# Three banks for turned states, two decay buffers, and a selective scan whose last fold moves to the next chunk

## What was changed

The PSUM banks become two for dA and three for hB, used in turn (`k % 2`, `g % 3`). The fold of a state stands five steps after its scan instead of four, and the last state's turn and its folds, which stood as a block at the end of an iteration, are spread over the first steps of the next one; acc has two buffers for that. The transposes of acc and the sum yT move from steps 0 to 3 to steps 6 to 13, and ScalarE makes z * Dp ahead of the sum. The products of the projections and of the FFN's gate and up are issued as single matmuls at steps of their own (`due`), those of the output and down products in pairs. The steps in STEPS are new. The loop instruction over the middle iterations is gone: all 18 are written out. A table of ones is filled on the chip instead of loaded. Phase 2 is untouched.

```diff
 STEPS = dict(
-    pe_xT=(0, 2), pe_gate_in=(3, 5, 7, 10, 12, 14, 15, 17), pe_bc=(20, 21), pe_dt=(24, 25, 27, 28, 30, 31, 35, 36), pe_bcT=40,
-    pe_out=(17, 21, 23, 24), pe_x1T=(32, 33), pe_gate_up=(37, 39, 43, 45, 47, 48, 50, 51, 52, 54, 56, 58), pe_down=(3, 9, 10, 12, 14, 16, 18, 19),
-    pe_xlT=(33, 38), pe_logits=41, pe_counts=53, act_ss=23, act_xn=40, act_hT=(2, 4), act_gate=(5, 8, 13, 17), act_bc=25, act_dt=(26, 29, 32, 37),
-    act_e=(31, 39), act_rounded=(36, 43), act_ln=46, act_c_tok=40, act_p_ss=27, act_x1n=30, act_hnT=(34, 35), act_ffn_gate=(38, 45, 46, 51, 54, 58),
-    act_row=25, act_xlT=(33, 39), act_probs=52, act_base=63, dve_z=(5, 9, 13, 18), dve_x1=(23, 24), dve_gate=(38, 44, 46, 50, 53, 57),
-    dve_gate_up=(39, 45, 49, 51, 54, 63), dve_row=(12, 18), dve_r_stats=19, dve_r_aggr=19, dve_logits=44, dve_choice=50, dve_slot=61,
-    pool_lost=(42, 44), pool_sum=(53, 55), pool_dt=(56, 61), pool_u=(62, 63), pool_x1x=37, pool_scatter=63, pool_a_rsqrt=31, pool_p_rsqrt=33,
-    pool_r_rsqrt=28, pool_b_rsqrt=34, act_first_fold=6, act_save=3, act_fold=9, pool_merge=0, pool_add=15,
+    pe_xT=(1, 7), pe_gate_in=(9, 9, 10, 10, 12, 12, 15, 15, 18, 18, 19, 21, 21, 21, 23, 23), pe_bc=(24, 24, 24, 24),
+    pe_dt=(26, 26, 26, 26, 28, 28, 28, 28, 31, 31, 32, 33, 36, 36, 37, 37), pe_bcT=43, pe_out=(15, 16, 16, 20, 20, 23, 23, 24), pe_x1T=(30, 35),
+    pe_gate_up=(37, 37, 39, 39, 39, 41, 47, 47, 49, 50, 50, 50, 50, 50, 50, 51, 55, 57, 59, 60, 60, 60, 61, 63),
+    pe_down=(0, 0, 0, 0, 2, 2, 2, 2, 4, 4, 5, 5), pe_xlT=(35, 39), pe_logits=47, pe_counts=50, act_ss=25, act_xn=58, act_hT=(5, 9),
+    act_gate=(11, 13, 18, 23), act_bc=26, act_dt=(28, 31, 34, 38), act_e=(34, 40), act_rounded=(37, 42), act_ln=47, act_c_tok=43, act_p_ss=26,
+    act_x1n=28, act_hnT=(35, 36), act_ffn_gate=(37, 41, 47, 51, 57, 61), act_row=31, act_xlT=(34, 40), act_probs=49, act_base=61,
+    dve_z=(10, 15, 20, 23), dve_x1=(22, 24), dve_gate=(38, 46, 48, 50, 56, 60), dve_gate_up=(39, 47, 49, 51, 58, 61), dve_row=(4, 6), dve_r_stats=9,
+    dve_r_aggr=16, dve_logits=47, dve_choice=49, dve_slot=55, pool_lost=(46, 48), pool_sum=(52, 57), pool_dt=(56, 58), pool_u=(57, 63), pool_x1x=41,
+    pool_scatter=63, pool_a_rsqrt=35, pool_p_rsqrt=32, pool_r_rsqrt=28, pool_b_rsqrt=31, act_first_fold=6, act_save=1, pe_acc=(6, 8, 10, 13),
+    dve_yT=(8, 9, 10, 12), act_zdp=(1, 4, 5, 10), act_fold=9, pool_merge=11, pool_add=15, dve_fold=5,
...
-            acc = sb("acc", [P, NT, DI])
+            acc_ring = [sb(f"acc{i}", [P, NT - 1, DI]) for i in range(2)]
+            acc_last = sb("acc_last", [P, DI])
+
+            def acc(par, t):
+
+                return acc_ring[par][:, t, :] if t < NT - 1 else acc_last[:, :]
...
-            dA = [bank(f"dA{i}") for i in range(3)]
-            hB = [bank(f"hB{i}") for i in range(2)]
+            dA = [bank(f"dA{i}") for i in range(2)]
+            hB = [bank(f"hB{i}") for i in range(3)]
...
-            def iterations(eng, iteration):
-
-
-                for i in range(-2, 2):
+            def iterations(iteration):
+
+
+                for i in range(-2, NCH + 2):
                     iteration(i, i % 2)
-                if NCH > 4:
-                    with eng.Fori(0, (NCH - 4) // 2) as k:
-                        iteration(k * 2 + 2, 0)
-                        iteration(k * 2 + 3, 1)
-                for i in range(NCH - 2, NCH + 2):
-                    iteration(i, i % 2)
 
             at = STEPS
 
+            def due(key, k):
+
+                return [j for j, step in enumerate(at[key]) if step == k]
...
-                return 1 if k == NS * DB - 1 else k % 3
+                return k % 2
+
+            def hB_bank(n, t):
+                g = n * NT + t
+                return 1 if g == NS * NT - 1 else g % 3
+
+            def hB_before(n, t):
+
+                g = n * NT + t
+                for j in range(g - 1, g - 6, -1):
+                    if hB_bank(*divmod(j % (NS * NT), NT)) == hB_bank(n, t):
+                        return j
...
+                            if k == at["act_save"]:
+                                save(i - 1, NS - 1)
...
-                            act.wait_ge(p_free[0], p_count(0, i, "acc2"))
-                            act.wait_ge(p_free[1], p_count(1, i, "acc3"))
+                            act.wait_ge(s["z_scaled"], 4 * (i - 1) + DB)
...
+                    if k in at["act_zdp"]:
+                        d = at["act_zdp"].index(k)
+                        if d == 0 and on("project", i - 1):
+                            act.wait_ge(s["dt_ready"], 2 * i + 2)
+                        act.activation(yT[:, d, :], z[1 - par][:, d, :], ACT.Copy, scale=dp_s[:, d:d + 1]).then_inc(s["z_scaled"], 1)
...
-                        dve.scalar_tensor_tensor(out=acc[:, t, :], in0=hB[t % 2][:, :], scalar=c_tok[par][:, t, n:n + 1], in1=acc[:, t, :],
+                        dve.scalar_tensor_tensor(out=acc(par, t), in0=hB[hB_bank(n, t)][:, :], scalar=c_tok[par][:, t, n:n + 1], in1=acc(par, t),
                                                  op0=ALU.mult, op1=ALU.add).then_inc(s["dve_folded"], 1)
...
-                            if n > 1:
-                                fold(n - 1, db)
+                            if k >= at["dve_fold"]:
+                                fold(i, par, *divmod(k - at["dve_fold"], NT))
+                        if on("feed", i) and k < at["dve_fold"]:
+                            fold(i - 1, 1 - par, *divmod(NS * DB - at["dve_fold"] + k, NT))
...
-                    if on("scan", i):
-                        for t in range(NT):
-                            fold(NS - 1, t)
...
-                    if k < DB:
-
-                        if k == 0 and on("project", i - 1):
-                            dve.wait_ge(s["dt_ready"], 2 * i + 2)
-                        dve.wait_ge(p_ready[k % 2], p_count(k % 2, i, f"acc{k}"))
-                        dve.scalar_tensor_tensor(out=yT[:, k, :], in0=z[1 - par][:, k, :], scalar=dp_s[:, k:k + 1],
-                                                 in1=pB[k % 2][:, :], op0=ALU.mult, op1=ALU.add).then_inc(p_free[k % 2], 1)
+                    if k in at["dve_yT"]:
+                        d = at["dve_yT"].index(k)
+                        dve.wait_ge(s["z_scaled"], 4 * c + d + 1)
+                        dve.wait_ge(p_ready[d % 2], p_count(d % 2, i, f"acc{d}"))
+                        dve.tensor_tensor(yT[:, d, :], pB[d % 2][:, :], yT[:, d, :], ALU.add).then_inc(p_free[d % 2], 1)
...
-                    def turn(n, t):
+                    def turn(i, n, t):
 
                         if t == 0:
                             pe.wait_ge(s["scan_done"], 64 * i + 4 * n + 4)
-                        if n > 0 or t > 1:
-                            left = (n, t - 2) if t > 1 else (n - 1, t + 2)
+                        g = hB_before(n, t)
+                        left, c = divmod(g % (NS * NT), NT), i if g >= 0 else i - 1
+                        if g >= 0 or on("scan", c):
                             if left in ON_ACT:
-                                pe.wait_ge(s["act_folded"], folds_by_act(i, *left))
+                                pe.wait_ge(s["act_folded"], folds_by_act(c, *left))
                             else:
-                                pe.wait_ge(s["dve_folded"], folds_by_dve(i, *left))
-                        elif some(v := i * len(ON_DVE)):
-                            pe.wait_ge(s["dve_folded"], v)
-                        transposes(hB[t % 2], [h[n % 2][:, db, t * P:(t + 1) * P] for db in range(DB)], s["ht_ready"])
+                                pe.wait_ge(s["dve_folded"], folds_by_dve(c, *left))
+                        transposes(hB[hB_bank(n, t)], [h[n % 2][:, db, t * P:(t + 1) * P] for db in range(DB)], s["ht_ready"])
 
                     if first(i, -1):
                         head()
                         return
                     for k in range(NS * DB):
                         if on("feed", i):
-                            feed(i, k)
+                            feed(i, par, k)
                         if on("project", i):
                             project(i, 1 - par, k)
                         if on("route", i):
                             route(i, k)
                         if on("scan", i) and k >= DB:
-                            turn(k // DB - 1, k % DB)
-                    if on("scan", i):
-                        for t in range(NT):
-                            turn(NS - 1, t)
+                            turn(i, k // DB - 1, k % DB)
+                        if on("feed", i) and k < DB:
+                            turn(i - 1, NS - 1, k)
...
-                    if k in at["pe_gate_in"]:
-                        d, kind = divmod(at["pe_gate_in"].index(k), 2)
+                    for n in due("pe_gate_in", k):
+                        (d, kind), j = divmod(n // 2, 2), n % 2
                         name, w = (("gate", w_gate_s), ("in", w_in_s))[kind]
```

(133 more changed lines are left out.)

15 lines of the change are left out of this document (6 added, 9 removed).

## What the kernel has to compute

```python
# block: d_inner 512, 16 states, FFN width 704
h = rmsnorm(x, norm1_w)
z = (h @ in_proj_w.T) * sigmoid(h @ gate_proj_w.T)
dt = softplus(z @ dt_w.T + dt_b);  Bm, Cm = split(z @ x_proj_w.T)        # 16 each
A = -exp(A_log)
# for every channel d and state n, along the tokens l:
#   s[l,d,n] = exp(dt[l,d] * A[d,n]) * s[l-1,d,n] + dt[l,d] * z[l,d] * Bm[l,n]
y = einsum('bldn,bln->bld', s, Cm) + z * Dp
x1 = x + y @ out_proj_w.T
hn = rmsnorm(x1, ffn_norm_w)
block = x1 + (silu(hn @ ffn_gate_w.T) * (hn @ ffn_up_w.T)) @ ffn_down_w.T
x = layernorm(x + block)
# experts: 8, capacity 1024 tokens each, hidden 1024
e = argmax(softmax(x @ wg));  pos = place of the token in its expert;  keep = pos < 1024
out = (relu(x @ w1[e] + b1[e]) @ w2[e] + b2[e]) * gate * keep
return layernorm(x + out)
```

## Where the time went without the edit

| what | value |
|---|---|
| median of the timed runs | 2819.09 us |
| profiled execution, its own time | 2833.25 us |
| its span | 2831.4 us |
| TensorE busy | 2344.7 us (83%) |
| VectorE busy | 2311.4 us (82%) |
| GpSimd busy | 2093.5 us (74%) |
| ScalarE busy | 1627.1 us (57%) |
| scans, one each of 1024 | 1273 ns |
| folds on VectorE, one each of 768 | 732 ns |
| mean granted clock of TensorE | 0.903 |

### One profiled run, no edit

How to read it: one execution, slowest core, us unless ns; L and a number is a source line. 1 busy time by engine, 2 the same in 40 slices (tenths; PEclk the granted TensorE clock), 3 DMA queues, 4 the chain that set the end, 5 groups by cost and what they waited for, 6 DMA issues and landing times. The chain is left out here.

```text
span 2831.4 us, 39542 instructions
## 1 busy us (share of the span) xinstructions
PE 2344.7 (83%) x10912; PEld 1562.2 (55%) x10912; DVE 2311.4 (82%) x3154; ACT 1627.1 (57%) x2956; POOL 2093.5 (74%) x1719
## 2 busy tenths in 40 slices
PE   5758797979797979797979797979796766999997
PEld 2445454646464546454645464545464543888886
DVE  2889999898989998999899989999999952466564
ACT  4657575757575757575757575757574521555442
POOL 0888979897989798979897979797989931122232
PEclk8869898989898989898989898989898887999998
DMA  7111102020202020202020202020101010323220
GB/s 230 53 36 40 52 24 68 24 69 24 67 24 69 23 68 24 69 24 68 24 69 24 68 24 69 24 68 24 60 23 60 16 52 28 109 66 104 76 77 31
DMA packets 84918, 152.19 MB, mean 54 GB/s; under 512 B 8876, under 2 KB 60402, under 8 KB 84672
## 3 DMA queue, kind: packets, MB, share of 16 engines
q1 hardware_dynamic: 78528, 132.83, 14.9%
q0 software_dynamic: 6144, 16.56, 1.6%
HBM read 115.38 MB, written 34.34 MB: 53 GB/s over the span
## 5 line engine op out<-in xcount | busy, mean ns | idle before, releaser
L373 POOL TENSOR_TENSOR ub<-u,b_all 128x512 f32<-128x512 f32 x1024 | 1283.7, 1277 | 174.7 <-DVE h L764 135.4
L764 DVE TENSOR_TENSOR_SCAN h<-dA,carry,ub 128x512 f32<-128x512 f32 x1024 | 1293.2, 1273 | 57.1 <-POOL ub L373 34.0
L535 ACT ACTIVATE dA<-dt,A 128x512 f32<-128x512 f32 x1024 | 695.9, 689 | 558.5 <-DVE h L764 536.1
L886 PE MATMUL hB<-cst,h 128*128 128x128 f32 x4096 | 678.4, 303 | 265.7 <-DVE h L764 195.3
L886 PEld LDWEIGHTS hB<-cst,h 128*128 128x128 f32 x4096 | 522.5, 155 | 609.6 <-issue 363.6
L741 DVE SCALAR_TENSOR_TENSOR acc<-hB,c_tok,acc 128x512 f32<-128x512 f32 x768 | 562.0, 732 | 106.9 <-PE hB L886 101.4
L1324 POOL DMA_INDIRECT out<-y,rows x64 | 73.3, 1145 | 273.7 <-DVE y L1288 259.1
L892 PE MATMUL aB<-z,w_dt_s 128*128 128x512 f32 x480 | 230.3, 602 | 16.9 <-ACT u L616 14.6
L413 POOL TENSOR_TENSOR part<-part,staged 128x512 f32<-128x512 f32 x176 | 224.7, 1277 | 0.8 <-ACT staged L566 0.6
L892 PE MATMUL pB<-hnT,w_fg_s 128*128 128x512 f32 (+1 forms) x384 | 203.1, 655 | 1.9 <-ACT hnT L659 1.8
L892 PE MATMUL pB<-w_fd_s,gu 128*128 128x256 f32 (+1 forms) x768 | 202.2, 394 | 0.9 <-DVE work L793 0.8
(11 more groups left out here) (188 smaller groups left out, 3647.6 us busy)
## 6 DMA issues: line engine op xcount, KB each, us to landing
b_all<-b_scratch SPq DMA_DIRECT2D x128, 512.0 KB, 4.6
b_all<-in_w SPq DMA_DIRECT2D x16, 1024.0 KB, 8.0
slots_dram<-row SPq DMA_DIRECT2D x16, 520.0 KB, 8.5
rows<-slots_dram SPq DMA_DIRECT2D x16, 520.0 KB, 3.7
xa<-in_x SPq DMA_DIRECT2D x16, 512.0 KB, 3.8
xp<-in_x SPq DMA_DIRECT2D x16, 512.0 KB, 6.9
out<-xlT SPq DMA_DIRECT2D x16, 512.0 KB, 3.3
w_dt_s<-in_w_dt SPq DMA_DIRECT2D x1, 1024.0 KB, 7.7
```

The lines of the kernel that those rows point to most:

```text
L373: pool.tensor_tensor(ub[n % 2][:, d, :], u[par][:, d, :], b_all[:, n % 8, :], ALU.mult).then_inc(s["ub_ready"], 1)
L535: act.activation(dA[dA_bank(k)][:, :], dt[par][:, db, :], ACT.Exp, scale=A[:, db, n:n + 1]).then_inc(s["da_ready"], 1)
L764: dve.tensor_tensor_scan(h[n % 2][:, db, :], dA[dA_bank(k)][:, :], ub[n % 2][:, db, :], carry[:, k:k + 1], ALU.mult, ALU.add).then_inc(s[" ...
L886: last = pe.matmul(to[:, k * rows:(k + 1) * rows], tile, ident[0:rows, 0:rows], start=True, stop=True, is_transpose=True)
```

## Forecast, written ahead of the run

VectorE, busy 128.6 of 142.3 us a chunk in phase 1, was taken as the bound. Gains of 8.5 us less 1 and 2 us gave 5.5 us in 16 chunks, 88 us: 2730 us, range 2680 to 2790 us.

## Measured

The edit saved 2.4% of the run time.

The kernel after the change took 2752.39 us (median, 2748.14 to 2759.27), the kernel before 2820.56 us beside it. The ratio is 0.9764 with a 95% interval of 0.9747 to 0.9781: 2.4% faster, 68 us.

The account below looks back on a forecast made before the run.

Parts of the forecast that it names:

- VectorE sets the time, and its idle time is what can be gained: Phase 1: VectorE is busy 128.6 of 142.3 us a chunk; taking from its 13.7 us idle shortens the chunk.
- 6 of the 7.3 us of waits for turned states go: Phase 1 chunk: of 7.3 us in which VectorE's folds wait for a state turned by TensorE, 6 us go.
- 1 of 1.2 us of scans waiting for a turn: Phase 1 chunk: of 1.2 us in which scans wait for a turn to release the state buffer, 1 us goes.
- 0.5 of 1.5 us for z: Phase 1 chunk: of 1.5 us in which VectorE's z waits for a projection, 0.5 us goes.
- three things side by side: Fold five scans after its state, third bank for turns, products as single matmuls or pairs: together they attack VectorE's waits for TensorE.
- About 1 us more where the iterations meet: Between iterations: the last turn and folds no longer stand as one block, a gain of about 1 us a chunk.
- The wait for GpSimd's first product stays at 1.7 us and may grow by 1 us: Phase 1 chunk: VectorE's 1.7 us wait stays, and may grow 1 us as VectorE comes to it earlier.
- Two decay buffers cost 2 us a chunk of scan waits, from the logarithm and its table loads: ScalarE, only one decay ahead, is held 4.5 us by logarithm and two table loads; new scan waits 2 us a chunk.
- strongest way to a slower kernel: Every ScalarE burst stops the scan with two decay buffers: 10 us a chunk, 2859 us; slower by over 0.5% had 0.07.
- Writing the loop out changes nothing: Loop over the middle iterations: writing it out was put at nothing that counts.

## Review

### Why the prediction was right, and where it was wrong

The prediction gave 2730 us in a range of 2680 to 2790 us and 0.87 for faster. Measured were 2752.39 us against 2820.56 us. Direction and range held; of the predicted 88 us, 68 came.

The main cause: VectorE, which is busy for 128.5 of 141.5 us in a chunk before and for 126.9 of 137.1 us after, waited less for TensorE, 3.9 us a chunk instead of 9.7 us. In the new step table that takes three parts together. With the last state's turn and folds put back as a block at the end of the iteration, the kernel took 2853.41 us; with only two banks in use for turned states, 2917.11 us; with three banks and the fold four steps behind the scan, 2848.64 us (the last two against 2760.95 us for the same kernel with both; in these three, one tanh of ScalarE stands two steps later, which by itself made no difference that can be told). VectorE's waits for TensorE were then 8.4, 12.6 and 14.4 us a chunk. Each put back alone loses more than the 68 us that were gained. These undone parts don't add up, as the step table was laid out for all of them.

**VectorE sets the time, and its idle time is what can be gained.** The first half held, and the second in the main: the chunk fell by 4.4 us, from 141.5 to 137.1 us, and 1.6 us of this is VectorE's work, which became shorter. The sum had put that at nothing.

**6 of the 7.3 us of waits for turned states go, 1 of 1.2 us of scans waiting for a turn, 0.5 of 1.5 us for z.** The mechanism was right and the first term too large. Over four chunks these waits fell from 7.1 to 2.9 us, from 0.9 to 0.4 us and from 1.3 to 0.4 us a chunk: 4.2, 0.5 and 0.9 us. The prediction put it down to three things side by side. The runs show that two of them, the third bank and the later fold, work as a pair: with the fold four steps behind the scan the bank is worth 10 us (2858.52 to 2848.64 us), and the later fold on two banks costs 59 us, because a bank that is folded a step later is also free a step later (TensorE's waits for folds rose from 18.5 to 85.6 us in 600 us). The Trainium skill (Perfetto Trace Analysis, "Optimizing Tensor Performance") advises to rotate independent matmul groups through different banks so that emptying one overlaps the next; here the bank pays 10 us with the reader four steps behind and 156 us with it five steps behind. That the products come as smaller pieces was not tested by itself.

**About 1 us more where the iterations meet.** Only half understood. TensorE was busy there for 6.09 of 14 us at a granted clock of 0.50, and needed the next 14 us at 0.82; after, both stretches had 1.00. One of its two waits there, 3.79 us for GpSimd's part of acc, went with the later place of the transposes of acc, which the prediction doesn't count; what this is worth by itself wasn't tried. With the block put back the kernel lost 101 us, 6 us a chunk, of which 3.7 us were VectorE waiting for down products that stood behind the block. Part of that loss is due to the new places of those products.

**The wait for GpSimd's first product stays at 1.7 us and may grow by 1 us.** Wrong in sign. It is gone: in four chunks 5.9 us before and no row after. That the last state's folds now stand between the first scans isn't the reason, as with the block of folds put back the wait is absent too: GpSimd starts the chunk's first product 9 us ahead of the first scan there, and 1.6 us ahead of it in the kernel before. Its jobs at the end of a chunk have earlier steps in the new table (`pool_dt` 56 and 58 instead of 56 and 61, `pool_u` 57 and 63 instead of 62 and 63), which would do this, but no run shows it by itself.

**Two decay buffers cost 2 us a chunk of scan waits, from the logarithm and its table loads.** This is the step that failed. The scans wait 6.1 us a chunk, between the 2 us of the sum and the 10 us that the prediction gave for its strongest way to a slower kernel. Of the longest wait, 3.57 us, most is ScalarE waiting 2.84 us for a product of TensorE with the next decay behind it, after the logarithm is done. With the tanh that takes this product two steps later the decay waits halved, 27.2 to 14.0 us in 600 us, and the time didn't fall (2760.95 us). With two decay buffers in the kernel before, nothing else changed, the kernel took 72 us more, 4.5 us a chunk, while its scans waited for decays only 0.7 us in four chunks: the price showed as waits for TensorE (38.9 to 53.0 us in four chunks), as ScalarE, which waited 190.4 us for scans instead of 130.3 us, did its later work later. And in a kernel with two banks for turned states two and three decay buffers took the same time, 2917.11 and 2918.65 us. So the buffer has a price, in the kernel before over twice the forecast, and it isn't read from the row that names the decay.

**Writing the loop out changes nothing.** Wrong. Written out in the kernel before, with nothing else changed, it took 2806.95 us against 2823.85 us, 17 us less, as much as a quarter of the measured gain. The gap of 3.4 us without a releaser was in the trace of before and was passed over.

The terms together: per chunk, waits for TensorE gave 5.8 us (9.7 - 3.9), where 7.5 + 1 us were forecast; the wait for GpSimd gave 1.5 us instead of costing 1 us; the loop gave 0.9 us and VectorE's shorter work 1.6 us, both put at nothing; decays cost 6.1 us instead of 2 us. That makes 3.7 us, and the other 0.7 of the 4.4 us lie in gaps too short to have a row. With only the decay term corrected, the forecast would have been 8.5 - 1 - 6.1 = 1.4 us a chunk, or 22 us. That the 68 us came as near to the 88 us as they did is therefore luck in part: two misses, 2.7 us on TensorE and 4.1 us on the decays, were mostly made up by 5.7 us a chunk that the sum didn't have.

What stays open: how the two decay buffers would compare with three in the kernel after, as its eight banks don't hold three of each; and what the new step table is worth by itself, which wasn't tried.

### What to carry to other kernels

A spare bank and a later reader belong together (here the bank was worth 10 us without the later reader and 156 us with it): count, for each bank, from the step that fills it to the step that frees it, and move both together. A wait row names who came last, not who is to blame; when an engine works its queue in order, a buffer taken from it can show up as waits two engines further on. A dense loop body should be checked for gaps with no releaser at the turn of the loop, and for a block of dependent work at its end that leaves TensorE idle and its clock at the lower level for the work behind it.

### What the runs showed that was not expected

- The turn of the loop instruction costs 2.8 us (17 us for six turns), with gaps of up to 3.4 us on VectorE and 4.3 us on ScalarE. Written out, the program moved fewer packets through one instruction queue, 92 instead of 150.
- Single parts moved the time by more than the whole change did: 156 us for one PSUM bank (2917.11 against 2760.95 us) and 88 us for one step of the fold's lag (2848.64 against 2760.95 us).
- 13.2 us of decay waits taken from each 600 us (27.2 to 14.0 us) came back as waits for turns and tanh results; the time stayed.
